# A drain of TensorE behind its products raises their semaphores, in all edge passes of a four-layer graph network

## The chip, the core and the metric

The kernel runs on one core of a Trainium2 chip. The metric is the device time of one execution in microseconds (us); lower is better. The engines are PE (TensorE), DVE (VectorE), ACT (ScalarE), POOL (GpSimd) and SP (SyncE); each runs its own stream of instructions in order, and they wait for one another by semaphores.

## What is computed

Node features x (6250 nodes x 128) go through four layers of message passing over the same 106250 edges (sorted by destination, one self loop per node among them). After each layer x is replaced by a layer norm of x plus the layer's result. The core of the layers, cut from the reference:

```python
# layers 0 and 3: graph attention, 4 heads of 32
alpha = leaky_relu(alpha_src[row] + alpha_dst[col], 0.2)
ex    = exp(alpha - segment_max(alpha, col)[col])
msg   = xt[row] * (ex / segment_sum(ex, col, n)[col])[..., None]
out   = segment_sum(msg, col, n)
# layer 1: an MLP on each edge (layer norm and gelu inside, 256 wide)
h   = gelu(layernorm(concat(x[row], edge_attr) @ W1 + b1))
agg = segment_sum(h @ W2 + b2, col, n);  u = gelu(layernorm(concat(x, agg) @ Wu + bu)) + x
# layer 2: 8 relations, gated
msg = (x @ W[rel])[src] + bias[rel];  gate = sigmoid(sum(msg * gw[rel]) + gb[rel])
out = relu(segment_sum(msg * gate, dst, n) + x @ loop_weight)
```

All of it is float32.

## The kernel before

**Tiling.** The edges are cut into 104 groups of 1024 (8 tiles of 128 edges). Since they are sorted by destination, the destinations of one group lie in one window of 128 nodes. A sum over destinations is then a product on PE: a one-hot matrix (edge x node of the window) times the rows of the edges, 8 products accumulated in one PSUM tile. Nodes are worked on in 13 units of up to 4 tiles, as soon as all groups that touch them are added.

**Four edge passes** follow each other, each over all 104 groups: the first gat pass (`gat_pass(net, 0)`), the mlp pass, the rel pass and the last gat pass. In each, POOL's `gather(n)` fetches the source rows of group n by 8 indirect DMAs of 128 rows (831 in a pass, since the last group is not full). The rows buffers form a ring of 8, so `gather(n)` waits until the sum of group n - 8 is in (semaphore `summed`), and POOL can be at most 7 groups ahead of it.

**A group in a gat pass.** `drive` writes out the order of each engine step by step; PE's is `turn(n-2)`, `spread_adc(n)`, `add_up(n-1)`, then pieces of node units:
- `spread_adc` (L1121): 8 products into `p_adc` bring the destination's attention terms to the edges; semaphore `adc_gathered`, for which DVE's `logits` (L886 and on) and SP's next loads wait.
- DVE computes the logits, ACT their exponential (`weights`, L1055 and L1056), DVE multiplies the rows with it (`weigh`, L906).
- `add_up` (L1129): 8 products into `p_sum`; semaphore `summed`, for which ACT's `copy_sums` (L1061), DVE's later `one_hot` and POOL's `gather` wait.
- ACT copies the sums out (L1061); on ACT the exponential of the next group stands behind this copy.
- `turn` (L1136, L1137): two transposes into `p_turn`; semaphore `sums_turned`, for which DVE's `add` (L913) waits.

**A group in the mlp pass.** PE's `edges(n)` (L1872) multiplies the edge attributes in two halves, each with its semaphore `edge_product`; DVE adds each half to the gathered rows (L1624), ACT squares them (L1789) and takes a root, DVE scales and shifts (L1630, L1632), ACT applies the gelu (L1799), and PE's `add_up(n-2)` (L1889) sums, 16 products with semaphore `summed`; DVE adds them (L1646). **In the rel pass** PE has one `add_up` per group (L1411), between DVE's `one_hot` (L1281) and `add` (L1287).

A product of float32 stands in the trace as two records, each with its own weight load; a burst of 8 products has 16 records.

**Fast and slow path.** Each engine's program has two versions; a flag computed on the chip picks the fast one if every group fits its window. With these inputs it is the fast one. The slow one (`slow_visits`, `slow_window`) is in the program and is not run.

Of the kernel before, what the change touches and what calls it, by code (L numbers as in the profile page):

```python
# [23 lines left out]
P = 128  # L24
F = 128
H = 4
# [696 lines left out]
def gat_pass(net, layer):  # L723
# [8 lines left out]
    with phase(net, names, ["gathered"], RING, ["operands_in", "hot_stored"], HALF) as s:  # L732
# [379 lines left out]
        @s.block.tensor  # L1112
        def _(pe):
            def spread_adc(n):

                k, half = n % 2, n % HALF
                pe.wait_ge(s.turned_onehot, n + 1)
                pe.wait_ge(s.operands_in[half], (n // HALF + 1) * 32)
                wait(pe, s.logits, n - 1)
                for t in range(T):  # L1120
                    end = nc.tensor.matmul(p_adc[k][:, t, 0:2 * H], hot_t[:, k, t * P:(t + 1) * P], adw[:, half, :], start=True, stop=True)  # L1121
                end.then_inc(s.adc_gathered, 1)

            def add_up(n):

                pe.wait_ge(s.messages, n + 1)
                wait(pe, s.sums_copied, n)
                for t in range(T):
                    end = nc.tensor.matmul(p_sum[:, 0:SUMS], hot[:, n % HALF, t, :], rows[:, n % RING, t, 0:SUMS], start=(t == 0), stop=(t == T - 1))  # L1129
                end.then_inc(s.summed, 1)  # L1130

            def turn(n):

                pe.wait_ge(s.sums_copied, n + 1)
                wait(pe, s.added, n)
                nc.tensor.transpose(p_turn[:, 0:P], sums[:, n % 2, 0:F], net.ident[:, :])  # L1136
                nc.tensor.transpose(p_turn[0:1 + H, P:2 * P], sums[:, n % 2, ONE:SUMS], net.ident[:, :]).then_inc(s.sums_turned, 1)  # L1137

            def turn_sums(unit, fast):

                pe.wait_ge(s.added, all_added(unit, fast))
                wait(pe, s.normed if last else s.tab_done, unit.u)
                for t in range(unit.tiles):
                    cols = slice((unit.first + t) * P, (unit.first + t + 1) * P)
                    nc.tensor.transpose(pa[:, t, :], net.acc[:, 0, cols], net.ident[:, :])
                    end = nc.tensor.transpose(pd[:, t, 0:1 + H], net.den[:, cols], net.ident[0:1 + H, 0:1 + H])
                end.then_inc(s.node_sums, 1)

            def turn_x(unit):

                pe.wait_ge(s.normed, unit.u + 1)
                for t in range(unit.tiles):
                    end = nc.tensor.transpose(pa[:, t, :], net.x[:, unit.first + t, :], net.ident[:, :])
                end.then_inc(s.x_turned, 1)

            def multiply(unit):

                pe.wait_ge(s.xt_ready, unit.u + 1)
                for t in range(unit.tiles):
                    end = nc.tensor.matmul(ph[t // 2][:, t % 2, :], xt[:, t, :], w1x[:, :], start=True, stop=True)  # L1160
                end.then_inc(s.node_product, 1)

            def slow_window(v, k):
                pe.wait_ge(s.turned_onehot, v + 1)
                for t in range(T):
                    end = nc.tensor.matmul(p_adc[0][:, t, 0:2 * H], hot_t[:, 0, t * P:(t + 1) * P], net.adc[:, bass.ds(k, 1), :].rearrange("p t h -> p (t h)"), start=True, stop=True)
                end.then_inc(s.adc_gathered, 1)
                pe.wait_ge(s.messages, v + 1)
                for t in range(T):
                    end = nc.tensor.matmul(p_sum[:, 0:SUMS], hot[:, 0, t, :], rows[:, 1, t, 0:SUMS], start=(t == 0), stop=(t == T - 1))  # L1170
                end.then_inc(s.summed, 1)
                pe.wait_ge(s.sums_copied, v + 1)
                nc.tensor.transpose(p_turn[:, 0:P], sums[:, 0, 0:F], net.ident[:, :])
                nc.tensor.transpose(p_turn[0:1 + H, P:2 * P], sums[:, 0, ONE:SUMS], net.ident[:, :]).then_inc(s.sums_turned, 1)

            def pieces(fast):
                rest = [] if last else [(turn_x, 6), (multiply, 7)]
                return [(lambda unit: turn_sums(unit, fast), 3)] + rest

            def fast():  # L1180
                drive(sh, [(turn, 2), (spread_adc, 0), (add_up, 1)], pieces(True))

            def slow():
                slow_visits(pe, sh, None, slow_window)
                drive_units(sh, pieces(False))
            pe.wait_ge(s.always, 1)
            if not last:
                pe.wait_ge(s.w_done, 1)
            pick(pe, net, fast, slow)


def rel_pass(net):
# [6 lines left out]
    with phase(net, names, ["gathered"], RING) as s:  # L1199
# [204 lines left out]
        @s.block.tensor  # L1404
        def _(pe):
            def add_up(n):
                pe.wait_ge(s.onehot, n + 1)
                pe.wait_ge(s.gathered[n % RING], landed(sh, n))
                wait(pe, s.added, n - 1)
                for t in range(T):  # L1410
                    end = nc.tensor.matmul(p_sum[n % 2][:, 0:P], rows[:, n % RING, t, :], hot[:, n % HALF, t, :], start=(t == 0), stop=(t == T - 1))  # L1411
                end.then_inc(s.summed, 1)

            def turn_x(unit):
                wait(pe, s.new_ready, unit.u)
                for t in range(unit.tiles):
                    end = nc.tensor.transpose(px[:, t, :], net.x[:, unit.first + t, :], net.ident[:, :])
                end.then_inc(s.x_turned, 1)

            def multiply(unit, fast):  # L1420

                pe.wait_ge(s.added, unit.after + 1 if fast else sh.NG * sh.NT)
                pe.wait_ge(s.xt_ready, unit.u + 1)
                wait(pe, s.variance, unit.u)
                for t in range(unit.tiles):
                    cols = slice((unit.first + t) * P, (unit.first + t + 1) * P)
                    nc.tensor.matmul(pu[:, t, :], net.acc[:, 0, cols], net.ident[:, :], start=True, stop=False)
                    end = nc.tensor.matmul(pu[:, t, :], xt[:, t, :], lw[:, :], start=False, stop=True)
                end.then_inc(s.node_product, 1)

            def turn_new(unit):
                pe.wait_ge(s.normed, unit.u + 1)
                for t in range(unit.tiles):
                    end = nc.tensor.transpose(px[:, t, :], net.x[:, unit.first + t, :], net.ident[:, :])
                end.then_inc(s.new_turned, 1)

            def tables(unit):
                pe.wait_ge(s.new_ready, unit.u + 1)
                wait(pe, s.tab_done, unit.u)
                for t in range(unit.tiles):  # L1440
                    end = nc.tensor.matmul(ph[t // 2][:, t % 2, 0:TAB], new_xt[:, t, :], net.gat_w[1][:, :], start=True, stop=True)
                end.then_inc(s.tab_product, 1)

            def slow_window(v, k):
                pe.wait_ge(s.onehot, v + 1)
                for t in range(T):
                    end = nc.tensor.matmul(p_sum[0][:, 0:P], rows[:, 0, t, :], hot[:, 0, t, :], start=(t == 0), stop=(t == T - 1))
                end.then_inc(s.summed, 1)

            def pieces(fast):  # L1450
                return [(turn_x, 2), (lambda unit: multiply(unit, fast), 3), (turn_new, 6), (tables, 7)]

            def fast():
                drive(sh, [(add_up, 0)], pieces(True))

            def slow():
                slow_visits(pe, sh, None, slow_window)
                drive_units(sh, pieces(False))
            pe.wait_ge(s.always, 1)
            pe.wait_ge(s.weights_in, 16)  # L1460
            pick(pe, net, fast, slow)


def mlp_pass(net):
# [6 lines left out]
    with phase(net, names, ["gathered"], RING, ["operands_in", "hot_in"], HALF, ["stored"], TABS) as s:  # L1471
# [397 lines left out]
        def _(pe):  # L1869
            def products(ring, half):  # L1870
                for j in range(T // 2):
                    end = nc.tensor.matmul(p_pre[half][:, j, :], eat[:, ring, half, :], w1e[:, j, :], start=True, stop=True)  # L1872
                end.then_inc(s.edge_product, 1)

            def edges(n):

# [5 lines left out]
            def add_up(n):  # L1882
# [4 lines left out]
                for b in range(2):  # L1887
                    for t in range(T):
                        end = nc.tensor.matmul(p_sum[k][:, b, :], rows[:, n % RING, t, b * F:(b + 1) * F], hot[:, half, t, :], start=(t == 0), stop=(t == T - 1))  # L1889
                end.then_inc(s.summed, 1)  # L1890

            def make_w2u(unit):
                if unit.u:
# [74 lines left out]
            def slow_window(v, k):  # L1968
                pe.wait_ge(s.onehot, v + 1)
                for b in range(2):  # L1970
                    for t in range(T):
                        end = nc.tensor.matmul(p_sum[0][:, b, :], rows[:, 0, t, b * F:(b + 1) * F], hot[:, 0, t, :], start=(t == 0), stop=(t == T - 1))
                end.then_inc(s.summed, 1)

            def fast():
                drive(sh, [(edges, 0), (add_up, 2)], pieces(True))
# [80 lines left out]
```

## Time and profile before

| | us |
|---|---|
| median of 3 runs | 4506.77 |
| lowest and highest | 4503.96 and 4507.35 |
| span of the profiled execution | 5314.6 |
| PE busy in it | 3112.7 (59%) |
| POOL busy in it | 3165.2 (60%) |
| DVE busy in it | 2515.0 (47%) |
| ACT busy in it | 1308.4 (25%) |

The profiled execution has no time of its own beside its span; it is one execution with the hardware profiler on, and 807.8 us longer than the median of the runs, which ran without it. Busy shares are averages over stages with different limits, and PE's records overlap one another. A row of the timeline gives start, duration, engine, line, operation and tiles, the number of merged instructions, and in brackets the engine's idle time before it with what ended it. PEld is PE's weight load, which runs beside its products. "remote" and "DMA rel_index" as the one that ended a wait mean here that the profile could not name the true one.

### The profile page before, as it was taken

How to read it: one execution, taken by the hardware profiler on the slowest of the kernel's cores; microseconds unless marked ns; L12 is line 12 of the kernel's file. 1: busy time of each engine (PE TensorE's matmuls, PEld its weight loads, DVE VectorE, ACT ScalarE, POOL GpSimd, SP SyncE). 2: the span in 40 equal slices, each digit the busy share in tenths (PEclk: the TensorE clock that was granted, in tenths of full speed). 3: DMA queues.
4: the chain of work that ended last, by engine and by line, in shares of the span. 5: the costliest groups of instructions: out<-in, count | busy, mean ns of one | idle time of the engine just before them, and what ended most of it. 6: DMA issues, size and time to landing. Idle time of an engine off the chain costs nothing. (4 is left out here: it accounts for less than half of the span.)

```text
span 5314.6 us, 52198 instructions
## 1 busy us (share of the span) xinstructions
PE 3112.7 (59%) x15416; PEld 2793.1 (53%) x15416; DVE 2515.0 (47%) x5316; ACT 1308.4 (25%) x3470; POOL 3165.2 (60%) x3335
## 2 busy tenths in 40 slices
PE   2666666666377787777871323333332666666666
PEld 2665666566366676666731223323231666666665
DVE  2344444445377878777870111112121454554555
ACT  0010010011267777777760000000000011111111
POOL 5666666663566666666206666666654666666662
PEclk6556556666689888988895566665665565555656
DMA  5444444443444444444241111111112333333331
GB/s 140 128 144 139 151 142 140 151 140 110 138 134 145 147 144 144 143 144 148 81 189 47 48 49 49 50 49 47 52 43 67 97 95 97 99 95 97 98 96 52
DMA packets 284107, 567.22 MB, mean 107 GB/s; under 512 B 108648, under 2 KB 157034, under 8 KB 283802
## 3 DMA queue, kind: packets, MB, share of 16 engines
q0 software_dynamic: 119664, 280.17, 20.3%
q1 hardware_dynamic: 157082, 278.92, 15.4%
q10 hardware_dynamic: 7056, 4.56, 0.3%
q8 instruction: 131, 2.15, 0.2%
q14 instruction: 174, 1.43, 0.1%
HBM read 465.83 MB, written 97.56 MB: 106 GB/s over the span
## 5 line engine op out<-in xcount | busy, mean ns | idle before, releaser
L840 POOL DMA_INDIRECT rows<-gat_table,src_i x1662 | 1568.6, 944 | 861.4 <-issue 464.9
L1593 POOL DMA_INDIRECT rows<-mlp_table,src_i x831 | 789.5, 950 | 527.0 <-issue 303.8
L1254 POOL DMA_INDIRECT rows<-rel_table,rel_i x831 | 783.9, 943 | 494.8 <-issue 343.4
L1129 PE MATMUL p_sum<-rows,hot 128*128 128x133 f32 x3328 | 781.6, 425 | 14.2 <-DVE rows L906 12.5
L1121 PEld LDWEIGHTS p_adc<-adw,hot_t 128*128 128x128 f32 x3328 | 688.1, 314 | 178.0 <-DVE hot_t L880 127.5
L1121 PE MATMUL p_adc<-adw,hot_t 128*128 128x8 f32 x3328 | 678.0, 342 | 147.7 <-DVE hot_t L880 108.4
L1129 PEld LDWEIGHTS p_sum<-rows,hot 128*128 128x128 f32 x3328 | 735.9, 326 | 17.2 <-DVE rows L906 15.6
L1411 PE MATMUL p_sum<-hot,rows 128*128 128x128 f32 x1664 | 324.5, 363 | 715.9 <-DVE hot L1281 365.9
L1411 PEld LDWEIGHTS p_sum<-hot,rows 128*128 128x128 f32 x1664 | 298.6, 272 | 744.3 <-DVE hot L1281 381.2
L1061 ACT COPY sums<-p_sum 128x133 f32<-128x133 f32 x208 | 56.4, 271 | 2211.6 <-DMA rel_index<-rel_i 1902.6
L1889 PE MATMUL p_sum<-hot,rows 128*128 128x128 f32 x3328 | 476.0, 310 | 201.8 <-ACT rows L1799 107.7
L1889 PEld LDWEIGHTS p_sum<-hot,rows 128*128 128x128 f32 x3328 | 461.3, 224 | 236.5 <-ACT rows L1799 123.5
L1136 PE MATMUL p_turn<-ident,sums 128*128 128x128 f32 x208 | 90.7, 436 | 781.1 <-ACT sums L1061 724.7
L906 DVE TENSOR_TENSOR rows<-rows,p_weight 128x1024 f32<-128x1024 f32 x208 | 253.7, 1220 | 610.5 <-ACT p_weight L1056 448.2
L1872 PE MATMUL p_pre<-w1e,eat 128*128 128x256 f32 x1664 | 436.8, 415 | 105.3 <-issue 104.4
L1136 PEld LDWEIGHTS p_turn<-ident,sums 128*128 128x128 f32 x208 | 35.5, 171 | 834.5 <-ACT sums L1061 772.8
L1287 DVE TENSOR_TENSOR acc_t<-acc_t,p_sum 128x128 f32 x104 | 29.8, 286 | 864.3 <-remote 775.9
L1872 PEld LDWEIGHTS p_pre<-w1e,eat 128*128 128x128 f32 x1664 | 337.3, 209 | 172.5 <-issue 123.3
L1789 ACT ACTIVATE junk<-rows 128x256 f32<-128x256 f32 x832 | 335.6, 404 | 294.5 <-DVE rows L1624 179.0
L1624 DVE TENSOR_TENSOR rows<-rows,p_pre 128x1024 f32<-128x1024 f32 x208 | 247.6, 1218 | 281.1 <-PE p_pre L1872 112.2
L1630 DVE SCALAR_TENSOR_TENSOR rows<-rows,stats,p_affine 128x256 f32<-128x256 f32 x832 | 335.1, 475 | 8.3
L886 DVE TENSOR_TENSOR z<-rows,p_adc 128x32 f32<-128x32 f32 x208 | 39.0, 188 | 561.1 <-remote 312.0
(239 smaller groups left out, 3693.9 us busy)
## 6 DMA issues: line engine op xcount, KB each, us to landing
drow<-in_dst_rows SPq DMA_DIRECT2D x208, 512.0 KB
hot_table<-hot SPq DMA_DIRECT2D x104, 512.0 KB
hot<-hot_table SPq DMA_DIRECT2D x104, 512.0 KB
rows<-gat_table,src_i POOLq DMA_INDIRECT x1662
rel_table<-rows SPq DMA_DIRECT2D x49, 512.0 KB, 2.6
eat<-in_edge_t SPq DMA_DIRECT2D x104, 128.0 KB
rows<-mlp_table,src_i POOLq DMA_INDIRECT x831
rows<-rel_table,rel_i POOLq DMA_INDIRECT x831
```

Source lines behind the costliest of these rows:

```text
L840: pool.indirect_dma_start(out=rows[:, n % RING, t, :], out_offset=None, in_=net.gat_table[:, :], in_offset=bass.IndirectOffsetOnAxis(ap=ne ...
L906: nc.vector.tensor_tensor(hr, hr, wt, ALU.mult).then_inc(s.messages, 1)
L1121: end = nc.tensor.matmul(p_adc[k][:, t, 0:2 * H], hot_t[:, k, t * P:(t + 1) * P], adw[:, half, :], start=True, stop=True)
L1129: end = nc.tensor.matmul(p_sum[:, 0:SUMS], hot[:, n % HALF, t, :], rows[:, n % RING, t, 0:SUMS], start=(t == 0), stop=(t == T - 1))
L1254: pool.indirect_dma_start(out=rows[:, n % RING, t, :], out_offset=None, in_=net.rel_table[:, :], in_offset=bass.IndirectOffsetOnAxis(ap=ne ...
L1411: end = nc.tensor.matmul(p_sum[n % 2][:, 0:P], rows[:, n % RING, t, :], hot[:, n % HALF, t, :], start=(t == 0), stop=(t == T - 1))
L1593: pool.indirect_dma_start(out=rows[:, n % RING, t, :], out_offset=None, in_=net.mlp_table[:, :], in_offset=bass.IndirectOffsetOnAxis(ap=ne ...
L1624: nc.vector.tensor_tensor(rows[:, slot, tt, :], rows[:, slot, tt, :], p_pre[half][:, :, :], ALU.add).then_inc(s.pre, 1)
L1630: nc.vector.scalar_tensor_tensor(rows[:, slot, t, :], rows[:, slot, t, :], stats[:, slot, 1, t:t + 1], p_affine[:, 0, :], ALU.mult, ALU.mult)
L1789: nc.scalar.activation(junk[:, t % (T // 2), :], rows[:, slot, t, :], ACT.Square, accum_out=stats[:, slot, 0, t:t + 1])
L1872: end = nc.tensor.matmul(p_pre[half][:, j, :], eat[:, ring, half, :], w1e[:, j, :], start=True, stop=True)
L1889: end = nc.tensor.matmul(p_sum[k][:, b, :], rows[:, n % RING, t, b * F:(b + 1) * F], hot[:, half, t, :], start=(t == 0), stop=(t == T - 1))
```

## The change

Ten places in the program that raised a semaphore with the last product of a burst raise it now with a drain of PE that follows it; nine of them stand in functions of the edge groups where the increment was `end.then_inc(...)`. A drain holds PE's sequencer until everything issued before it has completed, and then raises the semaphore. Waits, order and all other instructions stay as they are. The node units' products keep their form, and so does the transpose in the slow path of the gat pass.

```diff
                     end = nc.tensor.matmul(p_adc[k][:, t, 0:2 * H], hot_t[:, k, t * P:(t + 1) * P], adw[:, half, :], start=True, stop=True)
-                end.then_inc(s.adc_gathered, 1)
+                pe.drain().then_inc(s.adc_gathered, 1)
...
                    end = nc.tensor.matmul(p_sum[:, 0:SUMS], hot[:, n % HALF, t, :], rows[:, n % RING, t, 0:SUMS], start=(t == 0), stop=(t == T - 1))
-                end.then_inc(s.summed, 1)
+                pe.drain().then_inc(s.summed, 1)
...
                nc.tensor.transpose(p_turn[:, 0:P], sums[:, n % 2, 0:F], net.ident[:, :])
-                nc.tensor.transpose(p_turn[0:1 + H, P:2 * P], sums[:, n % 2, ONE:SUMS], net.ident[:, :]).then_inc(s.sums_turned, 1)
+                nc.tensor.transpose(p_turn[0:1 + H, P:2 * P], sums[:, n % 2, ONE:SUMS], net.ident[:, :])
+                pe.drain().then_inc(s.sums_turned, 1)
...
                    end = nc.tensor.matmul(p_sum[n % 2][:, 0:P], rows[:, n % RING, t, :], hot[:, n % HALF, t, :], start=(t == 0), stop=(t == T - 1))
-                end.then_inc(s.summed, 1)
+                pe.drain().then_inc(s.summed, 1)
...
                    end = nc.tensor.matmul(p_pre[half][:, j, :], eat[:, ring, half, :], w1e[:, j, :], start=True, stop=True)
-                end.then_inc(s.edge_product, 1)
+                pe.drain().then_inc(s.edge_product, 1)
...
                        end = nc.tensor.matmul(p_sum[k][:, b, :], rows[:, n % RING, t, b * F:(b + 1) * F], hot[:, half, t, :], start=(t == 0), stop=(t == T - 1))
-                end.then_inc(s.summed, 1)
+                pe.drain().then_inc(s.summed, 1)
```

These are, in turn, `spread_adc`, `add_up` and `turn` of the gat passes, `add_up` of the rel pass, and `products` and `add_up` of the mlp pass. The other four are the same edit in the three `slow_window` functions. In the order of instructions on PE the products stand as before.

## Rows read from the trace of the kernel before

**Rows 1.** The page, its header.

```profile
span 5314.6 us, 52198 instructions
```

**Rows 2.** Timeline, POOL, first gat pass: start us, us, engine, line, operation.

```profile
128.68 0.94 POOL L840 DMA_INDIRECT rows<-gat_table,src_i  x1 [0.30 <-issue]
```

**Rows 3.** Lines L840, L1593, L1254: count, ns min/median/max, first and last start us.

```profile
L840 POOL DMA_INDIRECT rows<-gat_table,src_i x1662: 938/944/1100, 51.1 to 5229.4; - x185
...
L1593 POOL DMA_INDIRECT rows<-mlp_table,src_i x831: 940/946/1324, 1339.3 to 2575.0; - x167
...
L1254 POOL DMA_INDIRECT rows<-rel_table,rel_i x831: 938/944/956, 2790.2 to 3967.9; - x167
```

**Rows 4.** Timeline, POOL, first gather of the mlp and last gat pass.

```profile
1339.28 0.94 POOL L1593 DMA_INDIRECT rows<-mlp_table,src_i  x1 [79.92 <-issue]
...
4024.95 0.95 POOL L840 DMA_INDIRECT rows<-gat_table,src_i  x1 [9.44 <-issue]
```

**Rows 5.** Timeline, first gat pass, the first sum and its consumer.

```profile
78.89 3.89 PE L1129 MATMUL p_sum<-rows,hot 128*128 128x133 f32 x16
...
140.61 0.27 ACT L1061 COPY sums<-p_sum 128x133 f32<-128x133 f32 x1 [67.35 <-DMA rel_index<-rel_i]
```

**Rows 6.** Timeline, PE and ACT, one steady step of the first gat pass.

```profile
643.67 0.27 ACT L1061 COPY sums<-p_sum 128x133 f32<-128x133 f32 x1 [10.55 <-PE p_sum L1129]
...
644.26 0.42 PE L1137 MATMUL p_turn<-ident,sums 128*5 128x128 f32 x1
644.27 3.54 PEld L1121 LDWEIGHTS p_adc<-adw,hot_t 128*128 128x128 f32 x16
644.48 3.42 PE L1121 MATMUL p_adc<-adw,hot_t 128*128 128x8 f32 x16
...
647.68 3.65 PEld L1129 LDWEIGHTS p_sum<-rows,hot 128*128 128x128 f32 x16
647.75 3.79 PE L1129 MATMUL p_sum<-rows,hot 128*128 128x133 f32 x16
...
655.39 0.27 ACT L1061 COPY sums<-p_sum 128x133 f32<-128x133 f32 x1 [11.23 <-DMA rel_index<-rel_i]
```

**Rows 7.** Timeline, first gat pass behind its last gather, sum and consumer.

```profile
1264.17 3.89 PE L1129 MATMUL p_sum<-rows,hot 128*128 128x133 f32 x16
...
1268.10 0.27 ACT L1061 COPY sums<-p_sum 128x133 f32<-128x133 f32 x1 [6.65 <-PE p_sum L1129]
```

**Rows 8.** Timeline, PE, last sums of the first gat pass and mlp pass.

```profile
1308.54 2.08 PE L1129 MATMUL p_sum<-rows,hot 128*128 128x133 f32 x16 [0.34 <-DVE rows L906]
...
2641.65 3.84 PE L1889 MATMUL p_sum<-hot,rows 128*128 128x128 f32 x32
```

**Rows 9.** Line L101 (waits written by a helper), PE's sequencer.

```profile
L101 PEldq EVENT_SEMAPHORE  x1029: 51/51/9787, 17.7 to 5299.2; - x172
```

**Rows 10.** The page, costliest groups: count, busy us, mean ns, idle before.

```profile
L1129 PE MATMUL p_sum<-rows,hot 128*128 128x133 f32 x3328 | 781.6, 425 | 14.2 <-DVE rows L906 12.5
...
L1411 PE MATMUL p_sum<-hot,rows 128*128 128x128 f32 x1664 | 324.5, 363 | 715.9 <-DVE hot L1281 365.9
```

**Rows 11.** Groups by form, PE's products of the gat passes' node units.

```profile
L1145 PE MATMUL p_node<-ident,acc_t 128*128 128x128 f32 x98 | 36.9, 377 | 14.6 <-ACT x_nodes L1081 12.1 <-issue 1.3 <-DVEq L984 1.2
...
L1160 PE MATMUL p_node<-w1x,xt 128*128 128x256 f32 x98 | 29.6, 453 | 1.0 <-ACT xt L1086 1.0
...
L1153 PE MATMUL p_node<-ident,x_nodes 128*128 128x128 f32 x49 | 12.2, 394 | 11.1 <-ACT x_nodes L1081 11.1
```

**Rows 12.** Timeline, PE and DVE, mlp pass behind its last gather.

```profile
2592.99 3.84 PE L1889 MATMUL p_sum<-hot,rows 128*128 128x128 f32 x32
...
2608.08 3.62 PE L1872 MATMUL p_pre<-w1e,eat 128*128 128x256 f32 x16
...
2612.37 2.34 DVE L1624 TENSOR_TENSOR rows<-rows,p_pre 128x1024 f32<-128x1024 f32 x2
...
2623.49 1.22 DVE L1624 TENSOR_TENSOR rows<-rows,p_pre 128x1024 f32<-128x1024 f32 x1 [0.26 <-PE p_pre L1872]
```

More of the change, by code:

```diff
@@ L1166, in slow_window @@
                     end = nc.tensor.matmul(p_adc[0][:, t, 0:2 * H], hot_t[:, 0, t * P:(t + 1) * P], net.adc[:, bass.ds(k, 1), :].rearrange("p t h -> p (t h)"), start=True, stop=True)
-                end.then_inc(s.adc_gathered, 1)
+                pe.drain().then_inc(s.adc_gathered, 1)
                 pe.wait_ge(s.messages, v + 1)
@@ L1447, in slow_window @@
                     end = nc.tensor.matmul(p_sum[0][:, 0:P], rows[:, 0, t, :], hot[:, 0, t, :], start=(t == 0), stop=(t == T - 1))
-                end.then_inc(s.summed, 1)
+                pe.drain().then_inc(s.summed, 1)
             def pieces(fast):
@@ L1889, in add_up @@
                         end = nc.tensor.matmul(p_sum[k][:, b, :], rows[:, n % RING, t, b * F:(b + 1) * F], hot[:, half, t, :], start=(t == 0), stop=(t == T - 1))
-                end.then_inc(s.summed, 1)
+                pe.drain().then_inc(s.summed, 1)
             def make_w2u(unit):
@@ L1972, in slow_window @@
                         end = nc.tensor.matmul(p_sum[0][:, b, :], rows[:, 0, t, b * F:(b + 1) * F], hot[:, 0, t, :], start=(t == 0), stop=(t == T - 1))
-                end.then_inc(s.summed, 1)
+                pe.drain().then_inc(s.summed, 1)
             def fast():
```

## The prediction

> **What bounds the kernel now.** I began with the header of the page. The profiled execution spans 5314.6 us [rows 1], the timed runs have a median of 4506.8 us: 807.8 us or 15% less. So the first task is to find which waits of this trace also exist in the timed runs; a sum made against the span alone would be about another execution.
>
> Second view: POOL in the timeline. While rows buffers are free, gathers start 1.25 us apart, 0.94 us of work and 0.30 us of issue each [rows 2]. A group of 8 gathers therefore costs 10.0 us. A pass has 831 gathers (1662 of L840 are two passes) [rows 3], so no pass can be shorter than 831 x 1.25 = 1039 us at this spacing, and four make 4155 us.
>
> Third, where the passes begin and end [rows 3, 4]. First to last gather: 51.1 to 1259.4, 1339.3 to 2575.9, 2790.2 to 3968.8, 4025.0 to 5230.4; together 4829 us, 674 us over the floor. Outside them lie 51 + 80 + 214 + 56 + 84 = 485 us.
>
> Fourth, what makes the 674 us. In the first fill PE's p_sum burst of group 0 ends by its record at 78.89 + 3.89 = 82.78, and ACT, which waits for nothing but that sum, starts at 140.61 [rows 5]. The steady step shows the same on a small scale: p_sum 647.75 to 651.54, ACT at 655.39, so 3.85 us late, and POOL, which wants the same semaphore for its next group, stands still meanwhile [rows 6]. Once gathers have ended the semaphore is prompt: p_sum ends at 1268.06, ACT starts at 1268.10 [rows 7]. PE's semaphores are thus late only under gathers, and only in the profiled execution is there room for this: take the floor of 4155 us, the 485 us outside, and shorten the tails, because a consumer that keeps up is one or two groups behind the last gather and not seven. The last p_sum bursts of the first two passes begin at 1308.5 and 2641.7, that is 49 and 66 us behind the last gathers [rows 8]; with some 10 us each instead, and the last pass like the first, 39 + 56 + 39 = 134 us go. 4155 + 485 - 134 = 4506 us, beside a median of 4506.8 (an estimate good to some 20 us). I conclude that the timed kernel is bound by POOL's gathers in all four passes, and the late semaphores belong to the profiled execution.
>
> **The change, part by part.** Nothing is removed or moved; each PE burst of an edge pass gets one drain that carries the increment. By the code that is 3 per group in each gat pass (p_adc, p_sum, p_turn), 3 in the mlp pass (two product halves, p_sum), 1 in the rel pass: 104 x 10 = 1040 drains. The slow path's drains don't run: the trace holds L1129 of the fast path, 3328 records in bursts of 16, which is 208 groups [rows 10].
>
> No row shows a drain of PE. Its price has two parts. Its own handling: PE's sequencer needs 0.05 us (median) for an instruction that handles a semaphore [rows 9]. And lost overlap, where PE has work at once: the next burst's first weight load now begins before the last product has ended, p_sum's at 647.68 against p_adc's end at 647.90 (0.22 us), p_adc's at 644.27 against p_turn's end at 644.68 (0.41 us) [rows 6]. I take 0.22 + 0.05 = 0.27 us and 0.41 + 0.05 = 0.46 us there, and 0.1 us where PE goes idle anyway and only the semaphore comes later. The bounds are 0.05 us (a drain that costs only its own handling) and 0.8 us (nearly two whole products in the open, at 0.425 us each [rows 10]). A gain from the drain itself has no row that would carry it: PE only does more.
>
> Gat passes, own pace of the loop sum - copy - turn - p_adc - sum: 655.39 - 643.67 = 11.72 us per step, less the 3.85 us of late semaphore, is 7.87 us [rows 6]. PE's node work adds 36.9/2 + 12.2 + 29.6 = 60.3 us in the first gat pass, 0.58 us per group [rows 11]. So 8.45 us against POOL's 10.0. The drains add 0.46 + 0.27 + 0.1 = 0.83: 9.28 us, still 0.7 under. POOL runs up to 7 groups ahead, so what a single node unit takes is evened out. Cost on the path: zero. What covers it is that 1.55 us; it is used up at 0.7 us per drain on the two that stand on the path.
>
> Rel pass: PE is idle for 715.9 us before its bursts [rows 10]. One drain per group, zero.
>
> Mlp pass, the thin place. In its tail, with no gathers and prompt semaphores, six p_sum bursts start from 2592.99 to 2641.65 [rows 8, 12]: 48.7 us for five groups, an own pace of 9.7 to 9.8 us, 0.2 us under POOL's. The question is whether PE sits in that loop. Mostly not: products from 2608.08, DVE's add of them only at 2612.37, with no idle time before it [rows 12]; the first half of the products was ready about 2.5 us before. DVE and ACT set the pace, PE has one to two us. The drains cost PE here 0.3 us behind p_sum, as behind p_adc, and as much between the halves. But once PE was the releaser, 0.26 us at 2623.49 [rows 12]. I book zero and keep the other case below.
>
> Tails: behind the last gather of each pass nothing covers a drain. Two groups x 0.83 in each gat pass, three x 0.4 in the mlp pass, 0.1 in the rel pass: 3.3 + 1.2 + 0.1 = 4.6 us; by the bounds 0.05 to 0.8 us for each of some 22 drains, 1 to 18 us. The sum is +4 to +5 us: **4511 us**.
>
> The Trainium skill, TensorE: Matmul & The Clock Gate, Part 2 ("Step-by-step"), says that successive matmuls hide the array's drain under each other's fill and that an isolated one shows it, some 175 ns. The overlap of 0.22 us in [rows 6] agrees in kind; an estimate by the page's figure would make the tails 3 us and not 4.6.
>
> **The rivals.** *A, the mlp pass tips over.* Its margin is 0.2 us per group. If the 0.6 us that two drains cost PE came through in full, its pace would be 10.4 us and the pass 0.4 x 104 = 42 us longer; if half came through, 10.1 and 10 us. For: own pace within 2% of POOL's, PE once the releaser [rows 12]. Against: PE's one to two us of slack. Middle: 4511 + 20 = 4530 us. It decides from 0.2 us per group on.
>
> *B, the lateness is real work of PE.* If PE truly worked until 655.39 in [rows 6], its records would be only a model, PE would pace the gat passes in the timed runs too, and each drain would add in full: 0.83 x 208 + 0.6 x 104 = 235 us, 4742 us; should half of it be covered, 4625. Against: [rows 7], where the same burst's record ends 0.04 us before its consumer starts, and the sum of the floor. A cheaper form of it is a drain at its upper bound of 0.8 us: 8.45 + 1.6 + 0.1 = 10.15, 0.15 x 208 = 31 us in the gat passes and as in A 42 us in the mlp pass, about 4590 us. On [rows 7] bears the Trainium skill, Perfetto Trace Analysis, "Tensor Engine Instruction", which says that ends of TensorE records are estimated and not observed; by that rule alone rival B could hold, without gathers the rows contradict it.
>
> *C, faster.* If late semaphores were also in the timed runs (then POOL's spacing must be shorter than 1.25 us there) and a drain's increment escaped what delays a product's, the gat passes could go to their own pace of 9.3 us: 0.7 x 208 = 146 us off, 4361 us. Against: the lateness looks like a product that has not been reported done, which a drain has to wait for too. *That the drain does nothing* (PE's sequencer is empty anyway) gives 4507 us and counts as no change.
>
> **How the numbers follow.** Forecast (covered by POOL, tails alone) 0.62, A 0.24, B in both forms 0.09, C 0.05. A measurement of this kernel tells 0.2%, 9 us, from no change. The forecast's own spread, 4500 to 4518, leaves a little over that limit, A's weak end (half a tenth) under it: faster 0.05, same 0.62, slower 0.33. The range must leave out at most 0.2: from 4499 it reaches over A's strong end to 4553 and leaves B and C out.
>
> **What would show it.** In the profile of the changed kernel: POOL's gathers still 1.25 us apart and the floor of four times 1039 us; in the tails (no gathers) the weight load behind a drain 0.3 to 0.5 us later than now against the last product's end; in the mlp tail p_sum bursts still about 9.8 us apart (A: 10.1 or more); under gathers, semaphores as late as before, so that the span stays near 5315 us, within 2%, and says little of the timed run. Wrong would be the forecast if the tail steps of the gat passes grew by over 1.4 us, if PE became the releaser of DVE's L1624 throughout the mlp pass, or if the time moved by more than 9 us while these steps stand.

## The result, and the profile after

| | before | after |
|---|---|---|
| median, us | 4505.7 (4 runs) | 4538.9 (4 runs) |
| lowest and highest, us | 4503.96 and 4507.35 | 4533.27 and 4543.41 |
| span of the profiled execution, us | 5314.6 | 4531.5 |

The change costs 33.2 us: ratio 1.0071, 95% interval 1.0059 to 1.0084. That is not the forecast of +4 to +5 us but the neighbourhood of rival A (4530 us). It lies within the stated range of 4499 to 4553 us, which had been drawn wide enough to hold A.

The page of after, its header, the busy time of each engine, and the clock granted to PE in 40 slices of the span (in tenths of full speed):

```profile
span 4531.5 us, 53238 instructions
...
PE 3081.6 (68%) x15416; PEld 2668.8 (59%) x15416; DVE 2509.0 (55%) x5316; ACT 1311.2 (29%) x3470; POOL 3177.0 (70%) x3335
...
PEclk7666666666899999999985666666656666666665
```

Beside [rows 1] the span is 783 us shorter, though the timed runs are longer. It agrees with them because this profiled execution is one of the four runs, the one of 4533.27 us. "Time and profile before" puts the 807.8 us beside the profiler, which the timed runs went without; the record doesn't bear that out. Every run from here on has a span on record, some 1.8 us below its time, and 57 further runs of the kernel before have spans of 4494.4 to 4504.1 us. Only the one of 5314.6 us stands apart. Busy time has hardly changed: POOL 3177 us for 3165, PE 3082 for 3113. What left the trace is idle time. It has 1040 instructions more, the drains.

The gathers of the gat passes, the rel pass and the mlp pass, and the sums of the mlp pass, answering [rows 3] (count, ns min/median/max, first and last start in us; the mlp pass's lines are 1594 and 1890 here, one further than before):

```profile
L840 POOL DMA_INDIRECT rows<-gat_table,src_i x1662: 943/947/1458, 51.4 to 4493.4; - x185
```

```profile
L1255 POOL DMA_INDIRECT rows<-rel_table,rel_i x831: 943/947/957, 2372.4 to 3410.4; - x167
```

```profile
L1594 POOL DMA_INDIRECT rows<-mlp_table,src_i x831: 945/949/1457, 1128.3 to 2173.7; - x167
its engine sat idle before it (us, times) until:
  issue: 290.2, 829
  PEq L1891: 0.6, 2
```

```profile
L1890 PE MATMUL p_sum<-hot,rows x3328: 274/275/583, 1163.1 to 2226.9; 128*128 128x128 f32 x196
```

From first to last gather the rel pass takes 1038 us, its floor; the mlp pass takes 1045.4 us, 7 over it. POOL waited there for a sum only twice, 0.6 us in all. Looking at POOL alone, nothing happened to this pass. The sums tell another story: from first to last record 1063.8 us for 103 steps, 10.33 us per group against 10.0 of gathers. The sums fall behind by a third of a microsecond per group, the ring of 8 buffers takes that up, and the bill comes when the gathers have ended: the last record of a sum starts 53 us behind the last gather. In e2 below, which has no drains in this pass, it is 34 us (2202.2 against 2168.1).

### The profile page after: what moved, and what is told of

The parts are those of the page before. It is cut to its first block and busy times, and to the rows that moved or that the text cites. A ratio compares the mean times of both kernels' runs of the same rounds, so it can differ in the third digit from the quotient of the medians.

```text
span 4531.5 us, 53238 instructions
## 1 busy us (share of the span) xinstructions
PE 3081.6 (68%) x15416; PEld 2668.8 (59%) x15416; DVE 2509.0 (55%) x5316; ACT 1311.2 (29%) x3470; POOL 3177.0 (70%) x3335
## 5 line engine op out<-in xcount | busy, mean ns | idle before, releaser
L840 POOL DMA_INDIRECT rows<-gat_table,src_i x1662 | 1574.7, 947 | 522.5 <-issue 522.2
L1121 PE MATMUL p_adc<-adw,hot_t 128*128 128x8 f32 x3328 | 610.2, 321 | 441.6 <-DVE hot_t L880 429.7
L1121 PEld LDWEIGHTS p_adc<-adw,hot_t 128*128 128x128 f32 x3328 | 592.7, 276 | 516.9 <-DVE hot_t L880 493.5
L1129 PE MATMUL p_sum<-rows,hot 128*128 128x133 f32 x3328 | 766.5, 420 | 52.7 <-issue 45.0
L1412 PE MATMUL p_sum<-hot,rows 128*128 128x128 f32 x1664 | 379.6, 421 | 604.1 <-DMA rows<-rel_table,rel_i 384.0
L1129 PEld LDWEIGHTS p_sum<-rows,hot 128*128 128x128 f32 x3328 | 715.5, 319 | 67.3 <-issue 58.0
L1890 PE MATMUL p_sum<-hot,rows 128*128 128x128 f32 x3328 | 432.5, 293 | 136.8 <-ACT rows L1800 129.1
L1873 PE MATMUL p_pre<-w1e,eat 128*128 128x256 f32 x1664 | 415.9, 393 | 47.9 <-DVEq L1772 18.5
L1873 PEld LDWEIGHTS p_pre<-w1e,eat 128*128 128x128 f32 x1664 | 302.3, 192 | 137.8 <-issue 101.8
L880 DVE TENSOR_TENSOR hot_t<-drow,p_adc 128x1024 f32<-128x1024 int32 x208 | 254.1, 1222 | 16.0 <-issue 0.4
L874 DVE TENSOR_TENSOR hot<-reld_all,p_keep 128x1024 f32<-128x1024 f32 x208 | 254.0, 1221 | 5.2 <-DMA adw<-adc_table 3.5
```

Source lines behind the costliest of these rows:

```text
L840: pool.indirect_dma_start(out=rows[:, n % RING, t, :], out_offset=None, in_=net.gat_table[:, :], in_offset=bass.IndirectOffsetOnAxis(ap=ne ...
L874: nc.vector.tensor_tensor(hot[:, half, :, :], tiled(net.reld[:, n, :], T, P), over_tiles(p_iota, T, P), ALU.is_equal).then_inc(s.onehot, 1)
L880: nc.vector.tensor_tensor(hot_t[:, k, :], drow[:, half, :], p_base.broadcast_to([P, GE]), ALU.is_equal).then_inc(s.turned_onehot, 1)
```

## Experiments

"Before" was measured anew beside each set of runs: 4501.4 us for e1 to e4, 4500.6 for e5 to e8, 4499.9 for e9 to e11, 4500.8 for e12. For each mlp pass I give its pace, which is the distance of the first and the last record of the sum divided by 103.

### e1 and e2: which pass carries it

e1 has the drains of the mlp pass alone:

```diff
-                end.then_inc(s.edge_product, 1)
+                pe.drain().then_inc(s.edge_product, 1)
...
-                end.then_inc(s.summed, 1)
+                pe.drain().then_inc(s.summed, 1)
```

e2 has all the others, in `spread_adc`, `add_up` and `turn` of the gat passes and `add_up` of the rel pass.

> Drains in the mlp pass alone (both halves of the products and the sum, 312 of the 1040 executed). Theory M, the mlp pass has tipped over and carries the whole change: its p_sum bursts stand 10.29 us apart in the trace of after against 10.0 us of gathers, 104 x 0.29 = 30 us; so +28 to +34 us over before, 4534 to 4540 us. Rival N, each drain costs the same wherever it stands (33.2 us / 1040 = 0.032 us): +10 us, 4516 us. Rival K, the first and last passes carry it: within 5 us of before. In its trace, if it is the kind of increment that makes the semaphores late under gathers: mlp pass with gathers 1.25 to 1.26 us apart, first gat pass still some 1208 us from first to last gather.

> Drains in both gat passes and the rel pass, none in the mlp pass (728 of 1040). Theory M: covered by the gathers, only tails and some hundredths elsewhere, +0 to +5 us, 4506 to 4511 us. Rival N: 728 x 0.032 = +23 us, 4529 us. Rival K: +28 to +34 us. In its trace: gat and rel passes near their floor of 1039 us, mlp pass with late semaphores as in before (1237 us from first to last gather).

Measured: e1 4531.3 us, +29.9 us, ratio 1.0068 (1.0055 to 1.0082). e2 4502.9 us, +1.5 us, ratio 1.0003 (0.9994 to 1.0012). 30% of the drains carry the cost, 70% of them next to none; theory M holds, rivals N and K fall. The sums of the mlp pass, e1 and then e2:

```profile
L1889 PE MATMUL p_sum<-hot,rows x3328: 274/275/582, 1159.8 to 2229.6; 128*128 128x128 f32 x196
```

```profile
L1890 PE MATMUL p_sum<-hot,rows x3328: 272/275/583, 1160.5 to 2202.2; 128*128 128x128 f32 x196
```

10.39 us per group with the drains, 10.11 without. Whom DVE waits for in this pass, from 1160 to 2170 us, e1 and then e2 (the waiting line, its releaser: us in total, times, longest):

```profile
DVE rows L1624 <- PEq L1873: 62.9, 66, 4.2
```

```profile
DVE rows L1625 <- PE p_pre L1873: 36.5, 43, 3.5
```

Even without drains DVE stood waiting for PE's products in 43 of some 100 steps. With them it is 66 steps and 26.4 us more, nearly the whole difference of 28.4 us between the two kernels. In the profiled execution of after, which has the same drains in this pass, the same wait is smaller, 55.2 us in 59 steps, and DVE waits 2.3 us for gathered rows besides; so this wait carries most of the cost, and single executions differ in how much. One part of both expectations missed: e1's gat passes and e2's mlp pass have no late semaphores, though their increments hang on products as before (below).

### e3 and e4: which drain within the mlp pass

e3 keeps only the drains behind the two halves of the products, e4 only the one behind the sum.

> Drains behind the two halves of the mlp pass's products alone, the sum's increment stays on its last product (208 drains). Theory M in the form that DVE waits for the second half (0.78 us at 1810.65 in the trace of after, 59.3 us in all): most of the cost is here, +18 to +30 us. In the form that each drain takes PE's time, 2 of 3 drains: +20 us. If the sum's drain is what costs: under +8 us. Rival N: +7 us.

> A drain behind the sum of the mlp pass alone (104 drains). Theory M by DVE's wait for the second half: +2 to +8 us, since DVE hardly waits for the sum (1.9 us in all after the change). By PE's time, 1 of 3 drains: +10 us. If the sum's drain is what costs: +25 us or more. Rival N: +3 us.

Measured: e3 4517.4 us, +16.0, ratio 1.0040 (1.0026 to 1.0053); e4 4515.8 us, +14.4, ratio 1.0035 (1.0021 to 1.0049). Together 30.4 us, beside 29.9 of e1: the parts add up. The sum's single drain costs about as much as the two of the products. The form in which only DVE's wait for the second half counts gave the sum 2 to 8 us; its interval is 9 to 22 us, so that form falls. The form that counts drains alike (20 and 10 us) lies within both intervals and isn't excluded. In both traces it is the same wait of DVE that grew; e3 and then e4:

```profile
DVE rows L1624 <- PEq L1873: 50.5, 59, 2.9
```

```profile
DVE rows L1624 <- PE p_pre L1872: 52.9, 56, 4.1
```

In e4 DVE waits 16 us more than in e2 for products that have no drain themselves. What stands ahead of them on PE is the sum with its drain, so they come late because PE was held there. By this reading, which e10 and e11 test below, PE is part of a loop: ACT's gelu releases the sum, the next group's products stand behind the sum in PE's order, DVE needs them, and DVE's scaling releases the next gelu.

### How much a drain holds PE

One step of the mlp pass in the timeline, the products of a group and DVE's two adds. After (start us, us, engine, line, in brackets the idle time and what ended it):

```profile
1806.53 1.59 PEld L1873 LDWEIGHTS p_pre<-w1e,eat 128*128 128x128 f32 x8
1806.53 4.06 PE L1873 MATMUL p_pre<-w1e,eat 128*128 128x256 f32 x16
...
1808.60 1.59 PEld L1873 LDWEIGHTS p_pre<-w1e,eat 128*128 128x128 f32 x8 [0.48 <-issue]
1808.65 1.22 DVE L1625 TENSOR_TENSOR rows<-rows,p_pre 128x1024 f32<-128x1024 f32 x1
...
1810.65 1.22 DVE L1625 TENSOR_TENSOR rows<-rows,p_pre 128x1024 f32<-128x1024 f32 x1 [0.78 <-PEq L1874]
```

And e2, without drains in this pass:

```profile
1803.22 3.32 PEld L1873 LDWEIGHTS p_pre<-w1e,eat 128*128 128x128 f32 x16
1803.22 3.72 PE L1873 MATMUL p_pre<-w1e,eat 128*128 128x256 f32 x16
...
1806.98 1.22 DVE L1625 TENSOR_TENSOR rows<-rows,p_pre 128x1024 f32<-128x1024 f32 x1 [0.43 <-PE p_pre L1873]
```

Without a drain the 16 weight loads run through in 3.32 us. With one between the halves, the second half's first load starts 0.48 us behind the end of the first half's last load, and the group takes 4.06 us for 3.72, 0.34 us more. Over all 104 groups the medians are 4.03 us in after and 3.62 in e2, 0.41 us more.

The clock granted to PE is not what costs: between 1200 and 2100 us it was 0.94 in e2, 0.96 in e1 and 0.97 in after, so it was higher with the drains, not lower.

**e9: held engine or later semaphore?** The increments stay on the products, and a bare drain follows each:

```diff
                 end.then_inc(s.edge_product, 1)
+                pe.drain()
...
                 end.then_inc(s.summed, 1)
+                pe.drain()
```

> The increments stay on the last products everywhere; in the mlp pass a bare drain follows each of them (312 drains without increment). Theory H, what costs is that PE is held until its products have ended (the weight loads behind a drain stand 0.4 us later in the trace of e1): as e1, +26 to +32 us over before. Theory S, what costs is that the semaphore of a drain comes later than that of a product: within 5 us of before. If both: between, near +15 us.

Measured: 4524.2 us, +24.3 us, ratio 1.0060 (1.0048 to 1.0073). Theory S falls: with the old semaphores in place, drains that raise nothing cost most of what the change costs. The point lies 1.7 us under what theory H allowed, and its six runs spread from 4520 to 4533 us; the intervals of e9 and e1 overlap, so whether the rest of 5.6 us is the semaphore's lateness isn't told. The profile makes that lateness small: in the gat pass of e1 (product) and of after (drain) ACT's copy starts behind the modelled end of the sum, first e1, then after:

```profile
658.60 2.06 PE L1129 MATMUL p_sum<-rows,hot 128*128 128x133 f32 x16
660.70 0.27 ACT L1061 COPY sums<-p_sum 128x133 f32<-128x133 f32 x1 [5.82 <-PE p_sum L1129]
```

```profile
650.02 3.56 PE L1129 MATMUL p_sum<-rows,hot 128*128 128x133 f32 x16 [0.23 <-issue]
...
653.64 0.27 ACT L1061 COPY sums<-p_sum 128x133 f32<-128x133 f32 x1 [6.64 <-PEq L1130]
```

660.66 to 660.70 is 0.04 us, 653.58 to 653.64 is 0.06, and these are also the medians over all 208 sums of either trace. The Trainium skill, TensorE: Matmul & The Clock Gate, Part 2 ("Step-by-step"), says that PE's sequencer takes up the next instruction without waiting for the array to finish, and that this is why successive matmuls are faster than single ones; e9 agrees in kind: a bare drain makes the sequencer wait, and that costs time.

### e5 to e8: the own pace of the passes

The gathers of one kind of pass are made lighter, so that the loop of PE, DVE and ACT shows its own pace: from group 8 on these kernels leave out 2 of a group's 8 gathers, and those rows keep old values. In e5 and e6 this is done in the gat passes, in e7 and e8 in the mlp pass; e5 and e7 have increments as before, e6 and e8 all the drains. The edit in the gat passes (in e7 and e8 the same stands in `gather` and `pre` of the mlp pass):

```diff
+def few(sh, n):
+    return range(min(6 if n >= RING else T, len(given(sh, n))))
...
-                for t in given(sh, n):
+                for t in few(sh, n):
...
-                dve.wait_ge(s.gathered[n % RING], landed(sh, n))
+                dve.wait_ge(s.gathered[n % RING], landed_few(sh, n))
```

> Increments on the products as before; in both gat passes groups 8 to 103 gather 6 of their 8 tiles (the other two keep old rows, so the output is not the reference's). The gathers of such a group then take 7.5 us, and the loop's own pace shows. By the prediction's own pace of 8.45 us for the gat passes: 2 x 96 x (10.0 - 8.45) = 298 us less, 4204 us. If the own pace is 7.5 us or less, gathers bound it still: 480 us less, 4022 us. If it is nearly 10 us (rival B of the prediction): within 60 us of before.

> The same with the change in all edge passes. By the prediction's prices (0.27 + 0.46 + 0.1 us of three drains per group) and own pace of 9.28 us: 2 x 96 x (10.0 - 9.28) = 138 us less than after, 4401 us; after the mlp pass's 30 us that is 160 us over the kernel with products' increments (e5). By the 0.4 us that each of the drains costs PE in the mlp pass of the trace of e1: two on the path, 0.8 x 192 = 154 us over e5 and 30 us of the mlp pass. If a drain costs its handling alone (0.05 us): 30 us of the mlp pass and some 20 us.

> Increments as before; in the mlp pass groups 8 to 103 gather 6 of 8 tiles (output not the reference's). Shows the mlp pass's own pace. By the prediction's 9.7 to 9.8 us: 96 x 0.25 = 24 us less, about 4480 us. If the pass already runs at its own pace of 10.08 us (the distance of p_sum bursts in e2): within 8 us of before. If its own pace is much lower than 9.7, more than 50 us less, and the step of the prediction that called it the thin place falls.

> The same with the change in all edge passes. Theory M: the pass with drains runs at its own pace of 10.3 us and not at that of the gathers, so fewer gathers give nothing: within 8 us of after, 4530 to 4540 us. If gathers still take part in setting the pace with drains: over 20 us less than after. The distance to e7 is then the drains' price in the open: 0.55 us per group (57 us) if own pace before is 9.75, 0.29 us (30 us) if it is 10.0.

Measured: e5 4079.8 us, ratio 0.9068 (0.9053 to 0.9083); e6 4179.4 us, 0.9282 (0.9267 to 0.9298); e7 4495.0 us, 0.9992 (0.9983 to 1.0002); e8 4532.8 us, 1.0073 (1.0056 to 1.0090).

**Gat passes.** The last gat pass's sums in e5 and then e6:

```profile
L1137 PE MATMUL p_sum<-rows,hot x1664: 274/428/590, 3216.9 to 4052.0; 128*128 128x133 f32 x185
```

```profile
L1137 PE MATMUL p_sum<-rows,hot x1664: 274/428/586, 3288.6 to 4159.5; 128*128 128x133 f32 x185
```

835.1 / 103 = 8.11 us and 870.9 / 103 = 8.46 us. In the first gat pass the paces are 7.66 and 7.97; there the lighter gathers still bind e5 (8 groups of 10.0 us and 96 of 7.5 make 7.69 on average, and POOL waits for a sum 0.3 us in all), so its own pace is 7.66 or less. By the times: 421 us less over 192 lighter groups is 2.19 us each, a pace of 7.8 us at most; the drains add 99.5 us, of which 30 belong to the mlp pass, and 69.6 / 192 = 0.36 us per group. The last gat pass, where the gathers don't bind, gives 0.35. So three drains on a loop cost some 0.35 us and not 0.83, and with them the slower of the gat passes is still 1.5 us per group below the gathers. They are covered, with much to spare. Neither time lies in what was expected for it: e5 was forecast at 4204 or at 4022 us, and e6 at 160 us or more over e5, or at some 50 (99.5 measured).

**Mlp pass.** A quarter of its gathers taken away is worth 5.6 us, which the interval doesn't tell from nothing. Sums of the mlp pass in e7 and then e8:

```profile
L1897 PE MATMUL p_sum<-hot,rows x3328: 272/275/583, 1160.1 to 2194.1; 128*128 128x128 f32 x196
```

```profile
L1898 PE MATMUL p_sum<-hot,rows x3328: 274/275/583, 1160.1 to 2227.7; 128*128 128x128 f32 x196
```

1034.0 / 103 = 10.04 us is the pass's own pace, with POOL out of the way; with the drains 1067.6 / 103 = 10.37 us, 0.33 us more. That POOL is out of the way its own waits show, for the sums, e7:

```profile
  PE p_sum L1897: 216.3, 75
```

The mlp pass had no margin at all: 10.04 us of its own against some 10.0 of gathers. Before the change the two were tied, and what the drains added to the loop came through.

### e10 to e12: PE taken out of the loop

In the mlp pass the sum stands one step later in PE's order, and with it DVE's add and the node units' pieces:

```diff
+    sh = sh._replace(units=tuple(unit._replace(at=unit.at + 1, tab=unit.tab + 1) for unit in sh.units))
...
-                drive(sh, [(pre, 0), (add, 3), (scale, 1)], pieces(True))
+                drive(sh, [(pre, 0), (add, 4), (scale, 1)], pieces(True))
...
-                drive(sh, [(edges, 0), (add_up, 2)], pieces(True))
+                drive(sh, [(edges, 0), (add_up, 3)], pieces(True))
```

e10 is this alone, e11 this with all the drains, e12 is e11 with the lighter gathers of e8.

> No drains; in the mlp pass PE sums a group one step later (lag 3 for 2), DVE adds one step later (4 for 3), and the node units' pieces of this pass stand one step later. PE then waits less for the gelu before it can go on to the next products. If the chain gelu - sum - next products - DVE's add of them is what gives the pass its own pace of 10.04 us, its pace falls below that of the gathers: 4 to 8 us less there, about one step (10 us) more behind the last gather: 4500 to 4512 us. If DVE and ACT alone give the pace: no change but the step, 4508 to 4514 us.

> The same order with all the drains of the change. If PE stood in the loop of the mlp pass through the gelu, the sum and the next products, the later sum takes it out and the drains are covered: 0 to 8 us over e10. If the drains' cost comes through in another way (DVE waits for the products whatever PE did before): 25 to 35 us over e10, as after over before.

> The kernel of e11 (all drains, the mlp pass's sum one step later), and groups 8 to 103 of the mlp pass gather 6 of 8 tiles (output not the reference's). Shows the own pace of the new order with drains, and so how much cover it has below the gathers' 10.0 us. If PE is out of the loop, DVE's 8.9 us of edge work per group and its node work give about 9.5 us: 96 x 0.5 = 48 us under e11, 4450 us. If its own pace is just under 10.0, within 8 us of e11. In after's order the same cut gave nothing (e8).

Measured: e10 4494.6 us, ratio 0.9987 (0.9978 to 0.9996); e11 4497.9 us, 0.9996 (0.9987 to 1.0005); e12 4478.1 us, 0.9949 (0.9932 to 0.9966). The same 1040 drains that cost 33.2 us in the old order cost 3.3 us in the new one. e10 came out below its expectation of 4500 to 4512 us: the extra step behind the last gather, put at 10 us, is not there. The last sum starts 27.7 us behind the last gather and not 34, since the sums no longer fall behind during the pass. DVE's wait in the mlp pass, e10:

```profile
DVE rows L1625 <- DMA rows<-mlp_table,src_i: 29.8, 41, 1.8
...
DVE rows L1625 <- PE p_pre L1873: 3.8, 2, 2.9
```

And e11:

```profile
DVE rows L1626 <- DMA rows<-mlp_table,src_i: 31.1, 36, 2.1
...
DVE rows L1626 <- PEq L1875: 3.1, 2, 2.3
```

DVE waits no longer for PE but for gathered rows: the pass is bound by the gathers, at 10.00 us per group in e10 and 10.03 in e11. e12 shows the cover that the new order has with drains:

```profile
L1899 PE MATMUL p_sum<-hot,rows x3328: 274/275/551, 1166.2 to 2175.7; 128*128 128x128 f32 x196
```

1009.5 / 103 = 9.80 us; by the times, e12 lies 21 us under e11 once each is set against its own before, 0.22 us per lighter group. I had expected 9.5: only 0.2 us of cover, not 0.5. What gives this 9.8 was not tried further. e10 is 5.3 us faster than before, a small gain that the interval just tells from none, and e11, with all the drains of the change, isn't told from before.

## Where the prediction held and where it failed, step by step

The forecast of 4511 us rested on one claim, that the gathers cover every drain but those in the tails. That claim failed in the mlp pass, and with it the number. The measured time lies within the range only because the range reached over rival A.

**POOL's gathers bind all four passes.** Right for the two gat passes and the rel pass: e2 puts 728 drains there for 1.5 us, and e5 and e6 show what they hide behind in the gat passes (the rel pass's own pace was not measured). For the mlp pass it was half right: there the gathers shared the bound with a loop of the same length, and the change made that loop the longer one.

**The late semaphores belong to the profiled execution.** Right as far as the timed runs go. The sum that led there, 4506 us, met the median partly by luck. In e2 the floor holds (1037 to 1043 us per pass) and the gat passes' tails are about 10 us as supposed, but the mlp pass's tail is 34 us and not 10, and the rel pass's shrinks from 22 us to 6, which the sum left out. A tail of 34 us says that in this pass the sums fall behind without any drain. The last forecast, that the profile of after would show them too and its span stay within 2% of 5315 us, was wrong: 4531.5. The semaphore that was 58 us late in [rows 5] is prompt in after, here the first sum and its consumer:

```profile
75.33 3.91 PE L1129 MATMUL p_sum<-rows,hot 128*128 128x133 f32 x16
...
79.30 0.27 ACT L1061 COPY sums<-p_sum 128x133 f32<-128x133 f32 x1 [9.83 <-PEq L1130]
```

It is not the drain that mends this: e1, e3, e4, e5, e7, e9 and e10 raise these semaphores with products as before, and none of their profiled executions is stretched (4529.4 us in e1), nor is any of the 57 further runs of the kernel before. What was different in the one execution of [rows 6] stays open.

**Prices on PE.** I took 0.27 us where p_sum follows p_adc. In after, a step with nothing else in the way:

```profile
658.30 2.11 PE L1121 MATMUL p_adc<-adw,hot_t 128*128 128x8 f32 x16 [2.43 <-DVE hot_t L880]
...
660.62 3.61 PEld L1129 LDWEIGHTS p_sum<-rows,hot 128*128 128x128 f32 x16 [0.30 <-issue]
```

The load starts 0.21 us behind the end of p_adc (660.41), where it started 0.22 us ahead of it in [rows 6]: 0.43 us for one drain, within the 0.3 to 0.5 that I gave as the sign. The two bursts of p_adc differ in length (2.11 and 3.42 us). Over all such pairs in e1 and in after, compared at like length, the medians differ by 0.42 us behind long bursts and 0.38 behind short ones. On the loop, though, three such prices gave 0.35 us in the gat passes and 0.33 in the mlp pass, where the sum had 0.83 and, in rival A, 0.6. Adding up the prices on one engine overstated the loop, because in many steps PE waits for another engine between its bursts (2.43 us for DVE's hot_t in the row above) and the held time falls into that wait. That reason is read from rows and wasn't tested by itself.

**Gat passes' own pace.** 8.45 and 9.28 us were forecast; at most 7.8, and 8.2 with drains, were measured (7.7 or less and 8.0 in the first pass, 8.1 and 8.5 in the last). Too high, on the safe side; the conclusion "covered" stood.

**Mlp pass: the step that failed.** "DVE and ACT set the pace, PE has one to two us ... I book zero." Two readings in it were wrong. The own pace of 9.7 to 9.8 us came from five steps behind the last gather of a disturbed trace; over the whole pass it is 10.04 us (e7), and the margin of 0.2 us was none. The rows of before held the reason. The last products of the pass start at 2619.83 us; the steps behind the sum of 2623.29 have a sum but no products any more:

```profile
2619.83 3.62 PE L1872 MATMUL p_pre<-w1e,eat 128*128 128x256 f32 x16
2623.29 3.73 PE L1889 MATMUL p_sum<-hot,rows 128*128 128x128 f32 x32
2633.18 6.05 PE L1889 MATMUL p_sum<-hot,rows 128*128 128x128 f32 x32 [6.16 <-ACT rows L1799]
```

The three full steps, 2592.99 to 2623.29, give 10.10 us each; the last two, 9.89 and 8.47, drew the mean down. And PE's slack was read from one step [rows 12], in which DVE happened to be late; the same group of rows held the step with PE as the releaser, and in e2 that is so in 43 steps. The cost per group of 0.3 us lies between the two forms of rival A (0.1 and 0.4), but its condition, "decides from 0.2 us per group on", had no such threshold. A's full form, 9.8 + 0.6 = 10.4 us, comes near the 10.37 of e8 by luck: its own pace was too short by about as much as its price was too high. The signs named for it did come: bursts over 10.1 us apart (10.33 in the pass), PE as the releaser of DVE's add.

**Tails.** 4.6 us were booked for all of them, 3.4 without the mlp pass's. e2 has those and measures 1.5 us, between -3 and +5 by its interval: compatible, not proven.

## What to carry to other kernels

When a pass is called covered, measure its own pace over the whole pass, not over the last few steps: lighten the engine that covers it and see whether the time moves. A margin of 2% read from five steps, two of which no longer do the full work, is no margin. Where a producer runs ahead through a ring of buffers, an overrun of the consumers doesn't show as a wait of the producer but as a longer tail behind its last item: compare the distance between last gather and last sum, before and after. And an instruction that holds an in-order engine is charged to whatever stands behind it there, so the remedy may be the order and not the instruction: moving the sum of the mlp pass one step later made the 1040 drains nearly free.

## What the runs showed of the hardware

A drain of PE costs the engine 0.34 to 0.43 us where bursts follow closely (second half of the products, p_sum behind p_adc). That is more than the overlap that it takes away (0.22 us) and a semaphore instruction (0.05 us) together [rows 6, 9]. The semaphore itself is hardly later than a product's, 0.06 us behind the modelled end for 0.04.

The row of a drain behind a burst of 8 products in the gat passes lasts about as long as that burst. Here the one behind p_sum in after (count, ns min/median/max):

```profile
L1130 PEldq DRAIN  x208: 1849/3812/3863, 75.4 to 4501.6; - x104
...
who waited for it (us, times):
  ACT sums L1061: 1660.1, 207
```

3.81 us beside a p_sum burst of 3.9, and the first of these rows starts at 75.4, where the first burst starts at 75.33: by these rows the sequencer had handed over the burst about when it began and stood in the drain while it ran. Behind the mlp pass's sum of 16 products, a burst of 3.84 us in most groups, the row lasts 2.17 us (median); the first starts at 1164.8, 1.7 us into its burst. Either way the duration of such a row is no price.

One execution of this kernel, the profiled one, took 18% longer than its timed runs, for a reason that neither the 13 other profiled executions nor 57 further runs of the same kernel repeat. Slack that is read from rows of such an execution can't be carried over to the timed runs; compare its span with their median first.
